# The last expert stage as one pipeline over batches, with a store of each batch when it is added

## The edit

The steps of the stage become one pipeline over batches. In step s TensorE turns batch s, makes the output product of batch s-2, then the hidden product and the logits of batch s-1; ScalarE and VectorE follow the same steps, and the hardware loops become straight code. Each batch of x is stored by a transfer of its own once its shared output is added, the last batch is added between the maxima and the gate, and the keep-awake products ahead of the flag's sum are 8 instead of 19. The function that stored x is gone; if any weight is routed, all of x is stored once more after the routed part. All semaphores are cleared in one block, and those that start from one get their increment from SyncE inside the first block.

```diff
--- before.py
+++ after.py
@@ -1922,12 +1922,14 @@
     hb = Banks(list(range(E)))
     with ExitStack() as ctx:
         sb = lambda n, s, t=F32: ctx.enter_context(nc.sbuf_tensor(f"{name}_sb_{n}", s, t))
-        sems, from_one = [], []
+        sems, from_one_later = [], []
 
         def sem(n, one=False):
 
             s = ctx.enter_context(nc.semaphore(f"{name}_{n}"))
-            (from_one if one else sems).append(s)
+            sems.append(s)
+            if one:
+                from_one_later.append(s)
             return s
         wr, ws1, ws2 = sb("wr", [P, KD, E]), sb("ws1", [P, KD, P]), sb("ws2", [P, D])
         w1, w2 = sb("w1", [P, E, KD, P]), sb("w2", [P, E, D])
@@ -1951,19 +1953,24 @@
         logits_full, gap_ready, exp_ready = sem("logits_full"), sem("gap_ready"), sem("exp_ready")
         any_ready, any_summed = sem("any_ready"), sem("any_summed")
         two = lambda n, one=False: [sem(f"{n}{i}", one) for i in range(2)]
-        s_full, s_relu, s_ready, s_y_full, s_y_read = (two("s_full", True), two("s_relu", True), two("s_ready", True),
-                                                       two("s_y_full", True), two("s_y_read", True))
+        s_full, s_relu, s_ready, s_y_full, x_done = (sem(n) for n in ("s_full", "s_relu", "s_ready", "s_y_full", "x_done"))
+        stored, stored_again = sem("stored"), sem("stored_again")
         c_ready, cT_full, cT_read = sem("c_ready"), sem("cT_full"), sem("cT_read")
         hb_full, act_ready, hb_read, cb_full, h_ready, h_used = (
             two(n, True) for n in ("hb_full", "act_ready", "hb_read", "cb_full", "h_ready", "h_used"))
         y_read = sem("y_read", one=True)
-        start_semaphores(nc, sems, from_one)
+        start_semaphores(nc, sems, [])
 
         with nc.Block() as block:
             @block.sync
             def _(sp):
                 for dst, src in ((wr, w["wr"].rearrange("(k p) n -> p k n", p=P)), (ws1, w["ws1"]), (ws2, w["ws2"])):
                     sp.dma_start(dst[:], src).then_inc(router_in, 16)
+                for x in from_one_later:
+                    sp.sem_inc(x, 1)
+                for b in range(B):
+                    sp.wait_ge(x_done, b + 1)
+                    sp.dma_start(io["out"][b].rearrange("(t p) d -> p t d", p=P), g.x[:, b * TT:(b + 1) * TT, :]).then_inc(stored, 16)
 
             @block.gpsimd
             def _(pool):
@@ -1973,14 +1980,15 @@
             @block.scalar
             def _(act):
                 norm_sqrt(act, g, sqrt_in, sqrt_out)
-                for b in range(B):
-                    act.wait_ge(xn_turned, b + 1)
-                    act.activation(xnT[:, :, b * S:(b + 1) * S], GP[b % 2][:], ACT.Copy).then_inc(xnT_ready, 1)
-                with act.Fori(0, B // 2) as i:
-                    for j in range(2):
-                        act.wait_ge(s_full[j], i + 2)
-                        act.wait_ge(s_ready[j], i + 1)
-                        act.activation(s_act[:, j], HB[j][:, 0], ACT.Relu).then_inc(s_relu[j], 1)
+                for s in range(B + 1):
+                    if s < B:
+                        act.wait_ge(xn_turned, s + 1)
+                        act.activation(xnT[:, :, s * S:(s + 1) * S], GP[s % 2][:], ACT.Copy).then_inc(xnT_ready, 1)
+                    if s >= 1:
+                        b = s - 1
+                        act.wait_ge(s_full, b + 1)
+                        at_least(act, s_ready, b - 1)
+                        act.activation(s_act[:, b % 2], HB[b % 2][:, 0], ACT.Relu).then_inc(s_relu, 1)
                 act.wait_ge(gap_ready, 1)
                 act.activation(ex[:], gap[:], ACT.Exp).then_inc(exp_ready, 1)
 
@@ -1989,41 +1997,34 @@
                 keep_awake(pe, g, YB[0][:, 0, :], 16)
                 pe.wait_ge(router_in, 16 * 3)
                 logits = LG[:].rearrange("p a n -> p (a n)")
-                for b in range(B + 1):
-                    if b < B:
-                        pe.wait_ge(xn_ready, b + 1)
-                        if b >= 2:
-                            pe.wait_ge(xnT_ready, b - 1)
-                        transpose_xn(pe, g, xn[:, b * TT:(b + 1) * TT, :], GP[b % 2]).then_inc(xn_turned, 1)
-                    if b:
-                        pe.wait_ge(xnT_ready, b)
-                        for t in range((b - 1) * TT, b * TT):
+                for s in range(B + 2):
+                    if s < B:
+                        pe.wait_ge(xn_ready, s + 1)
+                        at_least(pe, xnT_ready, s - 1)
+                        transpose_xn(pe, g, xn[:, s * TT:(s + 1) * TT, :], GP[s % 2]).then_inc(xn_turned, 1)
+                    if s >= 2:
+                        b = s - 2
+                        pe.wait_ge(s_ready, b + 1)
+                        at_least(pe, x_done, b - 1)
+                        for t in range(TT):
+                            op = pe.matmul(YB[b % 2][:, t], s_hT[:, b % 2, t * P:(t + 1) * P], ws2[:], start=True, stop=True)
+                        op.then_inc(s_y_full, 1)
+                    if 1 <= s <= B:
+                        b = s - 1
+                        pe.wait_ge(xnT_ready, b + 1)
+                        at_least(pe, s_ready, b - 1)
+                        for k in range(KD):
+                            op = pe.matmul(HB[b % 2][:, 0], ws1[:, k, :], xnT[:, k, b * S:(b + 1) * S],
+                                           start=(k == 0), stop=(k == KD - 1))
+                        op.then_inc(s_full, 1)
+                        for t in range(b * TT, (b + 1) * TT):
                             for k in range(KD):
                                 op = pe.matmul(logits[:, t * E:(t + 1) * E], xnT[:, k, t * P:(t + 1) * P], wr[:, k, :],
                                                start=(k == 0), stop=(k == KD - 1))
-                op.then_inc(logits_full, 1)
-
-                def shared_hidden(b, i, j):
-                    pe.wait_ge(s_ready[j], i + 1)
-                    for k in range(KD):
-                        op = pe.matmul(HB[j][:, 0], ws1[:, k, :], xnT[:, k, bass.ds(b * S, S)],
-                                       start=(k == 0), stop=(k == KD - 1))
-                    op.then_inc(s_full[j], 1)
-
-                def shared_out(i, j):
-                    pe.wait_ge(s_ready[j], i + 2)
-                    pe.wait_ge(s_y_read[j], i + 1)
-                    for t in range(TT):
-                        op = pe.matmul(YB[j][:, t], s_hT[:, j, t * P:(t + 1) * P], ws2[:], start=True, stop=True)
-                    op.then_inc(s_y_full[j], 1)
-
-                with pe.Fori(0, B // 2) as i:
-                    for j in range(2):
-                        shared_hidden(i * 2 + j, i, j)
-                    for j in range(2):
-                        shared_out(i, j)
-
-                keep_awake(pe, g, GP[0][:, 0, :], 19)
+                        if b == B - 1:
+                            op.then_inc(logits_full, 1)
+
+                keep_awake(pe, g, GP[0][:, 0, :], 8)
                 pe.wait_ge(any_ready, 1)
                 pe.wait_ge(fixed, 2)
                 pe.matmul(GP[0][:, 0, 0:E], ones[:], any_c[:], start=True, stop=True).then_inc(any_summed, 1)
@@ -2032,30 +2033,41 @@
             def _(dve):
                 wide = lambda a: a.rearrange("p (t a) -> p t a", a=1).broadcast_to([P, NT, E])
                 norm_factors(dve, g, sqrt_in, sqrt_out)
-                for t in range(NT):
-                    op = dve.tensor_scalar(xn[:, t, :], g.x[:, t, :], g.mean[:, t:t + 1], g.rstd[:, t:t + 1],
-                                           ALU.subtract, ALU.mult)
-                    if t % TT == TT - 1:
-                        op.then_inc(xn_ready, 1)
+
+                def normal(b):
+                    for t in range(b * TT, (b + 1) * TT):
+                        op = dve.tensor_scalar(xn[:, t, :], g.x[:, t, :], g.mean[:, t:t + 1], g.rstd[:, t:t + 1],
+                                               ALU.subtract, ALU.mult)
+                    op.then_inc(xn_ready, 1)
+
+                def hidden(b):
+                    dve.wait_ge(s_relu, b + 1)
+                    at_least(dve, s_y_full, b - 1)
+                    dve.scalar_tensor_tensor(out=s_hT[:, b % 2], in0=HB[b % 2][:, 0], scalar=0.0, in1=s_act[:, b % 2],
+                                             op0=ALU.max, op1=ALU.mult).then_inc(s_ready, 1)
+
+                def add(b):
+                    dve.wait_ge(s_y_full, b + 1)
+                    add_to_x(dve, g, b, YB[b % 2][:]).then_inc(x_done, 1)
+
+                normal(0)
+                normal(1)
+                for s in range(1, B + 1):
+                    if s + 1 < B:
+                        normal(s + 1)
+                    hidden(s - 1)
+                    if s >= 2:
+                        add(s - 2)
                 dve.wait_ge(logits_full, 1)
                 dve.tensor_copy(logit[:], LG[:].rearrange("p a n -> p (a n)")[:, 0:NT * E]
                                 .rearrange("p (t e) -> p t e", e=E))
```

(31 more changed lines are left out.)

## The computation

```python
def _L3_ffn_ref(x, Ws1, Ws2, W1, W2, Wr):
    xf = x.reshape(-1, D_MODEL)                      # 2048 x 256
    out_shared = _sq_relu(xf @ Ws1) @ Ws2            # expert dim 128
    logits = xf @ Wr                                 # 8 experts
    top_vals, top_idx = jax.lax.top_k(logits, TOP_K) # 2
    rw = jax.nn.softmax(top_vals.astype(jnp.float32), axis=-1).astype(x.dtype)
    onehot = jax.nn.one_hot(top_idx, N_EXPERTS, dtype=x.dtype)
    prob = jnp.einsum('tk,tke->te', rw, onehot)
    prob = jnp.trunc(prob)
    h = _sq_relu(jnp.einsum('td,edf->tef', xf, W1))
    y = jnp.einsum('tef,efd->ted', h, W2)
    out_routed = jnp.einsum('ted,te->td', y, prob)
    return (out_shared + out_routed).reshape(shape)
...
x = x + _L3_ffn_ref(_layernorm(x, axis=-1), ...)
```

## The kernel as it stood

| | us |
|---|---|
| time, median of 3 executions | 1742.79 (1739.1 to 1745.07) |
| time of the profiled execution | 1741.65 |
| its span | 1739.9 |
| TensorE matmul busy in the span | 1556.9 (89%) |
| VectorE / ScalarE busy | 953.4 (55%) / 719.6 (41%) |
| mean granted clock of TensorE | 0.953 of full speed |
| the last stage: first instruction to the end of the span | 1685.56 to 1739.9 |
| store of x: 2048 KB, from issue to landing | 7.9 |

### Its profile

How to read it: one execution, slowest core, us unless ns; L and a number is a source line. 1 busy time by engine, 2 the same in 40 slices (tenths; PEclk the granted TensorE clock), 3 DMA queues, 4 the chain that set the end, 5 groups by cost and what they waited for, 6 DMA issues and landing times. The chain is left out here.

```text
span 1739.9 us, 35259 instructions
## 1 busy us (share of the span) xinstructions
PE 1556.9 (89%) x12966; PEld 1211.9 (70%) x12966; DVE 953.4 (55%) x1942; ACT 719.6 (41%) x1585; POOL 557.4 (32%) x905
## 2 busy tenths in 40 slices
PE   7898798998799889999878999998779999999887
PEld 6565566687677656999755666665568887788766
DVE  2676465154666643222465667776546666666662
ACT  1465444330366632111125656766644333333211
POOL 2110016205655403000421246652016544444310
PEclk9798999999999989999978999999989999999987
DMA  5332095544766347997465555555040000000001
GB/s 150 87 76 51 2 338 220 205 135 163 179 164 143 72 163 281 352 339 291 129 167 135 130 111 119 124 115 120 6 142 3 30 32 32 31 32 26 2 7 49
DMA packets 95683, 215.53 MB, mean 124 GB/s; under 512 B 14528, under 2 KB 65088, under 8 KB 85920
## 3 DMA queue, kind: packets, MB, share of 16 engines
q1 hardware_dynamic: 80288, 184.51, 36.3%
q10 hardware_dynamic: 10624, 16.26, 2.5%
q0 software_dynamic: 4608, 12.59, 2.3%
HBM read 147.91 MB, written 65.40 MB: 123 GB/s over the span
## 5 line engine op out<-in xcount | busy, mean ns | idle before, releaser
L1083 DVE TENSOR_REDUCE a_sb_mx<-a_mx 128x4 f32<-128x1024 f32 x192 | 234.9, 1223 | 117.0 <-PE a_mx L902 114.6
L819 ACT ACTIVATE a_sb_probs<-a_ex 128x512 f32<-128x512 f32 x368 | 200.3, 600 | 146.1 <-PE a_ex L925 145.6
L1485 DVE RECIPROCAL a_sb_rden<-a_ot 128x256 f32<-128x256 f32 x64 | 111.1, 1737 | 44.2 <-PE a_ot L1358 44.2
L280 POOL DMA_INDIRECT a_sb_landing<-f_y_slots,g_pos x48 | 47.4, 988 | 260.6 <-POOLq L145 247.2
L925 PE MATMUL a_ex<-a_sb_QP,a_sb_KP 49*128 49x256 f32 x736 | 95.3, 336 | 27.9 <-ACT a_sb_probs L819 20.2
L938 PE MATMUL a_ot<-a_sb_probs,a_sb_v 128*32 128x256 f32 x1536 | 108.7, 403 | 7.5 <-ACT a_sb_probs L819 7.5
L925 PEld LDWEIGHTS a_ex<-a_sb_QP,a_sb_KP 49*128 49x128 f32 x736 | 59.0, 193 | 79.8 <-issue 53.7
L902 PE MATMUL a_mx<-a_sb_KP,a_sb_QP 48*128 48x256 f32 x768 | 90.4, 313 | 26.8 <-DVE a_sb_mx L1083 21.2
L1290 ACT ACTIVATE a_sb_whole<-a_gp 128x512 f32<-128x512 f32 x64 | 38.2, 597 | 168.3 <-PE a_gp L1310 168.3
L902 PEld LDWEIGHTS a_mx<-a_sb_KP,a_sb_QP 48*128 48x128 f32 x768 | 64.2, 201 | 39.6 <-DVE a_sb_mx L1083 26.3
L1470 DVE TENSOR_REDUCE a_sb_mx<-a_sc 128x2 f32<-128x256 f32 (+1 forms) x128 | 62.1, 547 | 41.4 <-PE a_sc L1327 41.2
(11 more groups left out here) (460 smaller groups left out, 3777.6 us busy)
## 6 DMA issues: line engine op xcount, KB each, us to landing
f_sb_wb<-f_w SPq DMA_DIRECT2D x20, 2052.0 KB, 11.0
a_q_moved<-a_sb_qs SPq DMA_DIRECT2D x24, 512.0 KB, 5.5
a_sb_QP<-a_q_moved SPq DMA_DIRECT2D x48, 256.0 KB, 4.5
a_k_moved<-a_sb_ks SPq DMA_DIRECT2D x16, 512.0 KB, 3.0
a_sb_KP<-a_k_moved SPq DMA_DIRECT2D x32, 256.0 KB, 5.5
a_sb_v<-g_values SPq DMA_DIRECT2D x8, 1024.0 KB, 5.1
a_sb_kvT<-ctxT SPq DMA_DIRECT2D x24, 256.0 KB, 3.8
a_sb_QP<-a_q_moved SPq DMA_DIRECT2D x48, 128.0 KB, 4.9
```

Source lines behind the costliest of these rows:

```text
L819: act.activation(probs[:, group % 3, 2 * (u % 2) + par], ex_of(par, b, u)[:], ACT.Exp, scale=scale)\
L1083: dve.tensor_reduce(pair, MX[:], AX.X, ALU.max, negate=True).then_inc(mx_read, 1)
L1485: dve.reciprocal(rden[:, n], OT[n][:, 1, :])
```

## A guess before measuring

The prediction took TensorE to bound the kernel where the change acts. An earlier flag (9.3 us) and the store off the path (8.25) gave 17.6, so 1742.8 - 17.6 = 1725.2 us, range 1720.5 to 1733 in 8 of 10 cases.

## On the chip

Run time went down by 1.3%.

| | before | after |
|---|---|---|
| time, median of 4 executions (us) | 1740.96 (1739.1 to 1745.07) | 1720.37 (1716.71 to 1722.92) |
| span of the profiled execution (us) | 1739.9 | 1720.0 |
| mean granted clock | 0.953 | 0.960 |

The ratio after to before is 0.987, with a 95% interval of 0.984 to 0.990: the kernel became faster by 1.0 to 1.6%. A fourth execution of before brought its median from 1742.79 to 1740.96 us.

The account below looks back on a forecast made before the run.

Parts of the forecast that it names:

- TensorE's clock: Last stage's pipeline: granted clock stays at 1.00 with logits between dense products; a fall for part costs up to 8 us.
- the entry to the stage: Start of the last stage: the prediction named no change there and counted no gain.
- The stage from its first product to the flag: Last stage: 22.5 us of TensorE work behind 1691.70, then the tail; flag near 1720.2, 9.3 us earlier.
- seven output products: TensorE work remaining in the pipeline behind 1691.70: 1.00 us per batch, 7.0 us in all.
- The waits on the way to the last logits: Pipeline up to the last logits: 0.5 us of waits, so that the logits end near 1714.7.
- the hidden products: TensorE work remaining in the pipeline behind 1691.70: eight at 0.88 us per batch, 7.0 us in all.
- The tail: From the end of the logits to the flag: copy, maxima, gap, one addition and gate, about 5.5 us.
- The store at the end: Behind the flag: the final store, from issue to end of span, leaves the path, giving back 8.25 us.
- the sum of 1725.2: Whole kernel: 1742.8 us less 17.6 us, the earlier flag (9.3) plus the final store (8.25).

## Review

### Why the mechanism came true and the time fell below the range

The forecast was 1725 us, between 1720.5 and 1733; the kernel took 1720.37 us, 0.13 us below the range. The gain has two main causes, and each was shown by undoing it. TensorE's clock no longer falls in the last stage: up to 8.65 of the 10.30 us by which the stage's end, the flag, comes earlier. And the store of the result no longer stands behind the flag: 8.58 us. The forecast had both. The step that failed is the entry to the stage, put at nothing without a reason, where 1.31 us went; beside it the stage itself was sized 1.0 us too long.

- **TensorE's clock, forecast to stay at full speed with the logits spread between larger products: it did.** Before, 17.3 us of the stage ran at the 1.2 GHz level, half of which, 8.65 us, is lost. TensorE was busy without a pause in these 17.3 us, and it had been alternating transposes with logits products of eight columns when the clock fell. The changed kernel shows 1.00 until TensorE has little left to do. With the logits of all batches put ahead of everything else again, and nothing else undone, 13.9 us fell back to half clock and the flag came 6.46 us later. With the batch's hidden product added behind each batch's logits in the old kernel, it kept 1.00 and did 7.7 us more work in 0.52 us less. The Trainium skill, TensorE: Matmul & The Clock Gate, section What's actually happening, says that the clock has a full and a half rate, 2.4 and 1.2 GHz, which a monitor sets by how busy the array was, and lists the lower one for an idle array. The two levels agree with the granted 1.00 and 0.51 here. That idleness brings the lower one doesn't agree: here it came in a stretch that the profile shows as 100% busy.
- **The stage from its first product to the flag, forecast to shorten by 9.3 us: it shortened by 10.30, a term mis-sized.** The forecast priced seven output products at 1.00 us each, half of a 2.00 us piece for two batches. Such a piece opened behind a wait, and the product behind a wait is the longer one. In the changed kernel six took about 0.87 us and one 1.13, 6.35 in all, 0.65 less than forecast. The waits on the way to the last logits, put at 0.5 us, came to one of 0.12 us in the chain. Smaller differences, 0.28 us less up to the first batch's logits and 0.2 us more in the hidden products, nearly cancel. The tail was right in size (5.5 us forecast, 5.66 measured from the end of the logits), but the path into it wasn't the logits': it ran from the last batch's hidden product through relu, square and an addition, with the last logits and output product beside it.
- **The store at the end, forecast to give back 8.25 us: 8.58 measured, a little short.** With one store put back behind the flag the tail grew by 8.12 us. The rest is that the old store also had blocks of its own, 0.87 us between flag and issue, less 0.41 us by which the one transfer of 2048 KB was shorter in the old kernel's trace (8.25 us from issue to the end of the span, against 8.66). The eight stores didn't slow the pipeline: with them it took 33.58 us from first product to flag, without them 33.60. The Trainium skill, DMA: Bandwidth & Descriptors, section Rules for kernel authors, advises to issue a transfer early, compute, and wait for it late. The trace agrees: 2.1 us from issue to landing for a batch, and 1.84 us from the flag to the end in all.
- **The entry to the stage, nothing forecast, 1.31 us measured: the step that was left out.** The diff also moved the increments of the semaphores that start from one out of the block that all engines wait for, and dropped ten of 23. The forecast followed the large parts and took the stage's start as fixed. With the 13 that remain put back, the entry grew from 0.78 to 1.50 us, 0.055 us each; 23 of them would be 1.27 us.
- **The range.** The time came out 4.8 us below the sum of 1725.2. The parts account for 2.3 of them: 19.9 us between the two traces against 17.6 forecast. Another 1.8 are the reference: the forecast subtracted from 1742.79 us, the median of three executions that spread over 6 us, and one more execution made it 1740.96. The last 0.7 is that the two medians lie 20.6 us apart and the two traced executions 19.9. The range's lower side, 4.7 us below the sum, had room for any two of the three. Four executions of the changed kernel spread over 6.2 us, so on which side of the edge, 0.13 us away, their median fell is chance.

What stays open: why the clock fell 8.4 us behind the stage's first product in the kernel before and 10.05 us behind it with the logits put first, and how the 3.84 us that undoing the order didn't give back divide. A shorter stretch at half clock in that run (13.9 against 17.3 us) accounts for 1.7 of them. The rest would be pauses between the old rounds (TensorE idled 0.7 us from 1711.70 to 1724.00) and the last output product, 0.87 us, now beside the tail; no run separated these, nor the hardware loops from straight code. Each of these readings of the clock rests on one traced execution of its kernel: it fell in both kernels in which only transposes come between the logits products, and in none of the four in which hidden products do too. Whether one transfer issued at the last addition would have done nearly as well as eight was not tried.

### What to carry to other kernels

A stretch of transposes and narrow products (eight columns) on a fully busy TensorE can halve its clock (17.3 us at 0.51 here), and the larger products behind it pay too (5.6 of these us): look at the granted clock by stage, not at the busy share alone, and try interleaving narrow products with larger ones of the same data. A final store goes beside the computation that follows the last write, batch by batch: that was worth 8.12 us here. And read every line of a diff that lies in a block that all engines wait for: 13 semaphore increments there cost all of them 0.72 us.
